# Ten opening transfers of x and of the gate and up weights, regrouped into six

**Profile.** One profiled execution on the slowest core, in us unless ns is written; L12 is line 12 of the kernel. 1 busy time (PEld: TensorE's weight loads), 2 busy tenths in 40 slices (PEclk: granted clock), 3 DMA queues, 4 the chain that ended last, 5 costly groups with the idle time before them and its releaser, 6 DMA issues.

```text
span 133.1 us, 2224 instructions; the slowest of 8 cores (131.6 to 133.1 us)
## 1 busy us (share of the span) xinstructions
PE 124.1 (93%) x800; PEld 111.5 (84%) x800; DVE 88.4 (66%) x227; ACT 72.9 (55%) x144; POOL 64.4 (48%) x75
## 2 busy tenths in 40 slices
PE   5979997999999999999997989999999999999970
PEld 5969876998888899779787878888899999999970
DVE  0657796684575967988896886986869277454320
ACT  4055997929999235054551186378166273967300
POOL 2222199049699859715326339156049002487500
PEclk9999999999999999999999999999999999999999
DMA  4799970000000000000000000000000001200022
GB/s 152 140 241 382 317 226 5 0 2 2 0 0 5 0 0 0 0 5 0 0 0 0 0 2 0 5 0 0 0 0 0 5 0 73 85 5 0 0 79 79
DMA packets 3033, 6.02 MB, mean 45 GB/s; under 512 B 592, under 2 KB 720, under 8 KB 3024
## 3 DMA queue, kind: packets, MB, share of 16 engines
q1 hardware_dynamic: 3024, 5.90, 14.3%
HBM read 4.85 MB, written 1.05 MB: 44 GB/s over the span
## 4 chain that ended last, share of the span: by engine, by line


## 5 line engine op out<-in xcount | busy, mean ns | idle before, releaser
L443 POOL TENSOR_TENSOR hid_lo<-hid,hid_hi 128x512 fp32r<-128x512 f32 (+1 forms) x28 | 29.1, 1057 | 21.7 <-ACT hid_hi L533 21.5
L666 DVE TENSOR_TENSOR hid<-gated,up_ps 128x512 f32<-128x512 f32 (+1 forms) x30 | 17.4, 579 | 12.9 <-PE up_ps L759 6.2
L431 POOL TENSOR_TENSOR rstd<-var_eps,minus_half 128x2 f32<-128x2 f32 x12 | 9.3, 777 | 30.7 <-DVE var_eps L626 30.7
L759 PE MATMUL gate_ps<-xt_hi,gate_up_hi 128*128 128x256 f32 (+1 forms) x64 | 17.1, 348 | 0.9 <-ACT gate_up_hi L483 0.9
L533 ACT ACTIVATE hid_hi<-hid 128x512 fp32r<-128x512 f32 (+1 forms) x30 | 15.9, 545 | 3.1 <-DVE hid L666 3.0
L524 ACT ACTIVATE gated<-gate_ps 128x512 f32<-128x512 f32 (+1 forms) x24 | 11.8, 492 | 9.3 <-PE gate_ps L759 8.6
L759 PE MATMUL gate_ps<-xt_lo,gate_up_hi 128*128 128x256 f32 (+1 forms) x64 | 16.5, 339 | 0.1
L759 PE MATMUL up_ps<-xt_lo,gate_up_hi 128*128 128x256 f32 (+1 forms) x64 | 16.3, 336 | 0.0
L759 PE MATMUL up_ps<-xt_hi,gate_up_hi 128*128 128x256 f32 (+1 forms) x64 | 16.3, 336 | 0.0
L759 PEld LDWEIGHTS gate_ps<-xt_lo,gate_up_hi 128*128 128x128 f32 x64 | 11.0, 189 | 1.6 <-DVE xt_lo L649 0.3
L620 DVE BATCH_NORM_STATS2 bn<-resid 128x6 f32<-128x256 f32 x24 | 9.0, 417 | 4.8 <-DMA resid<-x 4.6
(11 more groups left out here) (133 smaller groups left out, 337.6 us busy)
## 6 DMA issues: line engine op xcount, KB each, us to landing
gate_up_int<-gate_up SPq DMA_DIRECT2D x6, 256.0 KB, 7.7
resid<-x SPq DMA_DIRECT2D x4, 256.0 KB, 5.3
turned_qk<-down SPq DMA_DIRECT2D x1, 768.0 KB, 9.5
cross<-qkv SPq DMA_DIRECT2D x2, 256.0 KB, 9.4
rope_sb<-rope SPq DMA_DIRECT2D x1, 512.0 KB, 8.9
out<-resid SPq DMA_DIRECT2D x1, 512.0 KB, 2.9
out<-resid SPq DMA_DIRECT2D x2, 256.0 KB, 2.5
prob<-qkv SPq DMA_DIRECT2D x1, 256.0 KB, 9.8
```

The source lines that it names most:

```text
L431: nc.gpsimd.tensor_tensor(rstd[:, half], var_eps[:, half], minus_half[:], ALU.pow).then_inc(rstd_ready, 1)
L443: nc.gpsimd.tensor_tensor(hid_tile(hid_lo, m), hid[:, m % 3, tokens], hid_tile(hid_hi, m).bitcast(F32), ALU.subtract).then_inc(hid_lo_read ...
L666: nc.vector.tensor_tensor(hid[:, m % 3, tokens], gated[:, m % 2, tokens], up_ps[m % 2][:, tokens], ALU.mult).then_inc(hid_ready, 1)
L759: product = nc.tensor.matmul(out, lhs_t, rhs, start=(first and n == 0), stop=(last and n == len(terms) - 1))
```

**Old kernel.**

| | us |
|---|---|
| time, median of 3 (range) | 134.23 (134.04 to 134.41) |
| the profiled execution, its own time | 134.88 |
| its span on the slowest core | 133.1 |
| spans of the eight cores | 131.6 to 133.1 |
| busy: TensorE | 124.1 (93%) |
| busy: VectorE | 88.4 (66%) |
| busy: ScalarE | 72.9 (55%) |
| busy: GpSimd | 64.4 (48%) |

**Task.**

```
x = x + 0.5 * ffn(layernorm(x))      # 16 batches of 512 tokens x 256, float32
x = x + attention(layernorm(x))      # one head of 256, rotary positions, biases on q, k, v
x = x + 0.5 * ffn(layernorm(x))
ffn(x) = down(silu(x @ gate.T) * (x @ up.T))
# gate, up: 768 x 256 int32, down: 256 x 768 int32, each times 1/127
```

**Modification.** The two halves of batch 0 are loaded by one transfer of 512 KB with rows of 4 KB, and both halves wait for its semaphore. The six transfers of gate and up weights, 256 KB each with rows of 2 KB, become three of 512 KB with rows of 4 KB, each with one semaphore for two chunks. The halves of batch 1 stay as they were. The order of the bytes in the queue is the same.

```diff
-        x_loaded = [[sem(f"x{b}{h}_loaded") for h in range(2)] for b in range(BATCHES)]
-        gate_up_loaded = [sem(f"gate_up_loaded{h}") for h in range(CHUNKS)]
+        x_whole_loaded = sem("x0_loaded")
+        x_loaded = [[x_whole_loaded] * 2, [sem(f"x1{h}_loaded") for h in range(2)]]
+        gate_up_loaded = [sem(f"gate_up_loaded{h}") for h in range(0, CHUNKS, 2)]
...
+            def load_first_x():
+                sp.dma_start(resid[:, 0], x[0].rearrange("(p t) d -> p t d", t=TILES)).then_inc(x_whole_loaded, 16)
+
...
-            def load_gate_up(h):
-                sp.dma_start(gate_up_int[:, h], w_gate_up[:, h]).then_inc(gate_up_loaded[h], 16)
+            def load_gate_up(pair):
+                chunks = slice(2 * pair, 2 * pair + 2)
+                sp.dma_start(gate_up_int[:, chunks], w_gate_up[:, chunks]).then_inc(gate_up_loaded[pair], 16)

             def load_all():
-                load_x(0, 0)
-                load_x(0, 1)
+                load_first_x()
                 load_gate_up(0)
+                load_x(1, 0)
                 load_gate_up(1)
-                load_x(1, 0)
+                load_x(1, 1)
                 load_gate_up(2)
-                load_gate_up(3)
-                load_x(1, 1)
-                load_gate_up(4)
-                load_gate_up(5)
                 sp.dma_start(down_int, w_down).then_inc(down_loaded, 16)
...
             def gate_up_weight_hi(h):
-                act.wait_ge(gate_up_loaded[h], 16)
+                act.wait_ge(gate_up_loaded[h // 2], 16)
```

More of the change, by code:

```diff
@@ L389, in program @@
                     sp.dma_start(down_int, w_down).then_inc(down_loaded, 16)
-                    for b in range(BATCHES):
-                        load_x(b, 0)
-                        load_x(b, 1)
+                    load_first_x()
+                    load_x(1, 0)
+                    load_x(1, 1)
                 for b, (start, stop) in STORES:
```

**Effect.** Run time went up by 1.8%.

The kernel became slower: 136.61 us (median of six, 135.94 to 137.89) against 134.09 us for the kernel before beside it (134.04 to 134.41). The ratio is 1.0185, 95% interval 1.0135 to 1.0235, outside the predicted range of 133.5 to 134.9 us. Ratios in this document leave out executions more than 1.5% above the fastest of the same kernel; this concerns five of the nine executions of one kernel, the one in which only the first statistics wait for both halves of x. The profiled execution took 136.84 us with a span of 135.0 us, against 134.88 and 133.1.

A forecast was written before the change was run, and what follows sets the result against it. The prediction took the first gate product's start to set the end: x 0.3 us later, weights at about 8.0 us, at most 0.44 us to gain, conversion at 8.1 to 8.2, sum about zero; 134.2 us, range 133.5 to 134.9.

The forecast's parts named there:

- no change: Whole kernel: a time within 0.3% of the kernel before, given a chance of 0.36.
- their order in the queue stayed the same: DMA queue: later transfers were taken to keep their order of bytes; no size given.
- +0.3 us on the x path: Opening, from x's transfer to its turned copy xt_hi: x completes as a whole, 0.3 us later, xt_hi ready at 8.1.
- the sum: Start of the first gate product: later x and earlier weights together start the conversion at 8.1 to 8.2, change about zero.
- land at about 8.0 us: Opening, weight path: half as many rows and issues bring the first two weight chunks in at about 8.0 us.
- a pair at 8.8: Opening, weight path: if 2 KB rows were not what slowed the queue, the first two chunks land together at 8.8 us.
- The opening is what sets the end: TensorE, busy in nearly every slice from 8.9 us: the end moves roughly as the first gate product's start, 8.88 us.
- the 0.9 us wait of TensorE near 20 us: TensorE's wait for normalised x (xn): comes from VectorE's order of work and moves along with the opening.
- The way named as the strongest to the other side: Opening: weights at 8.8, x at 4.1, TensorE 0.6 us late, 134.8 us; slower by over 0.3% had chance 0.33.

**Why the prediction was wrong.**

The prediction was 134.2 us, no change. Measured were 136.61 against 134.09 us, a ratio of 1.0185 (1.0135 to 1.0235).

**The main cause.** The change made the first statistics of x wait for all 512 KB of batch 0, and on three of the eight cores that moved the start of the statistics by 1.7 to 2.7 us. In the profiled executions the first statistics started at 3.37 to 4.24 us before and at 3.98 to 6.10 us after. With x alone made one transfer the kernel was as slow as with the whole change (ratio 1.0188); with x put back in halves and the weights left in pairs it was at 1.0043. With all transfers as before and only the wait for both halves added, the first statistics moved to 4.15 to 6.76 us, the ratio from the four shortest of nine executions was 1.0078 (1.0035 to 1.0120), and the median of all nine 136.97 us beside 134.73. The late landing itself is not new: all of batch 0 was in at 4.09 to 6.78 us on the eight cores before, and at 3.96 to 6.08 after. The kernel before had hidden this tail: on seven of eight cores it never waited for the second half, whose statistics came at 6.0 to 6.9 us by VectorE's own order, 2.6 us or more after the first half's. It is true of the transfers only that their order in the queue stayed the same: in rows of 4 KB the first half of x no longer goes ahead of the second.

**The step that failed: "+0.3 us on the x path".** It was a term of the sum, taken from the rate of the DMA: some 500 KB had passed by 3.3 us, so the whole of x was thought to be in soon after. But the bytes that passed are not all x, as weights are moved at the same time (on the last core of the changed kernel some 690 KB had passed by 4.5 us, with x not in), and a transfer counts as landed when the last of its parts has. On core 1, where the term was read, the statistics moved by 0.50 us; on the core that ended last by 2.7, and the first product by 2.4. The Trainium skill, DMA: Bandwidth & Descriptors, section "Why a DMA increments its semaphore by 16 and not by 1", says that a transfer runs on up to 16 engines that finish independently and that only the full count of 16 means that all data has landed. The trace agrees: on the core that ended last the semaphore of x was raised 16 times, 15 times between 3.94 and 4.85 us and once more at 6.08.

**One core was read where eight decide.** The sum was made on the core that was slowest before, where the second half landed 2.9 us after its issue. The same trace had 4.8 and 5.6 us on two other cores. After the change six cores had spans of 132.0 to 133.2 us, about as before; the other two gave 134.7 and 135.0. A median core would have borne out "no change"; the time is that of the last.

**A term that the sum lacked.** TensorE idled 2.16 and 2.34 us before its first turn on these two cores, and after that its granted clock was near 0.5, 1.2 of 2.4 GHz, on the last core from 9.1 to 12.6 us. There the stretch between the first turn and the second took 0.94 us more than before. A core of the same execution that idled 1.76 us kept the full clock. With eight more idle transposes ahead of the turn no fall showed on the slowest core and the ratio sank from 1.0185 to 1.0088, with x still late, though not by as much (5.39 us at the latest, for 6.10). The Trainium skill, TensorE: Matmul & The Clock Gate, section "Part 1: The HAM clock gate", has an idle engine at 1.2 GHz and a busy one at 2.4. The clock on these cores agrees in its two levels; the fall showed at 9.1 us on the last core, 0.6 us after the engine had begun to work again.

**The weights.** The prediction took the first pair of weight chunks, now one transfer, to land at about 8.0 us, and saw the danger in a pair at 8.8, where it had read the second chunk in the kernel before; that chunk's conversion began at 8.9. In the changed kernel this pair landed at 6.4 to 8.1 us, and no first conversion waited for it on any core, as ScalarE copied the later x first. By themselves the pairs cost something: with x in halves, ScalarE waited for them on seven of eight cores, up to 1.16 us, and the ratio was 1.0043 (1.0011 to 1.0075). Since x whole with and without the pairs gave 1.0185 and 1.0188, no such cost shows on top of the other.

**What held.** The opening is what sets the end: the 0.9 us wait of TensorE near 20 us moved along unchanged (on the last core it ended at 20.23 us and now at 23.38), and there 3.14 us of delay at the second turn came out as 3.1 us of span. The way named as the strongest to the other side, a slower kernel at 134.8 us, had the right direction, but it rested on weights at 8.8 and x at 4.1.

**What stays open.** Why the tail is so long on some cores. With the weights issued only after x had landed, x came at 3.94 to 4.95 us in one execution: a tail of about 1 us without weights of the same core behind it. Whether the rest is made by those weights, by other cores, or by chance of that execution was not settled. Nor was it settled whether one transfer adds a share beyond the wait for both halves: the ratios differ, the landings do not. How the loss splits between late x and the clock is not shown either.

**What to carry to other kernels.**

Merging transfers merges their completions: before it, look for the first user of the first part, and read in the trace before, on every core, when the rest lands and how much slack it has. Sum bytes to bound a landing only from below; take the latest core, not the median, when the slowest sets the time. If an engine that filled its start with idle work will now wait longer, price the clock as well as the wait.

**What was not expected of the hardware.**

With 512 KB issued 0.74 us into the span of every core, the first statistics after their landing started between 3.98 and 6.10 us in one execution, 2.1 us apart. On the last core the DMA moved nothing for a while before that, in the stretch from 1.5 to 7.5 us in 40 slices of 0.15 us, after:

```profile
GB/s 0 0 0 27 109 191 273 218 355 328 328 382 410 410 300 300 273 273 218 191 55 27 0 0 0 27 164 273 246 218 246 232 205 246 287 191 314 369 410 437
```

From 4.8 to 5.25 us the rate is 0, although x was not used until 6.10. By the semaphore events 15 of the 16 parts of x were in by 4.85 us and the last at 6.08; no run here says what that part waited for. By 4.5 us the slices sum to about 690 KB, more than all of x: a sum of bytes did not tell when x was in.

A granted clock of 1.000 did not mean full speed in one trace: in the kernel with transfers as before and a wait for both halves, the core with the latest x had this figure on record, and its eight idle transposes took 1.92 us, against 1.04 on cores at full clock.
